# Expert products in column strips of 32, tokens turned on VectorE, output weights in a ring

**Profiler page.** One profiled execution on the slowest core, in us unless ns is written; L12 is line 12 of the kernel. 1 busy time (PEld: TensorE's weight loads), 2 busy tenths in 40 slices (PEclk: granted clock), 3 DMA queues, 4 the chain that ended last, 5 costly groups with the idle time before them and its releaser, 6 DMA issues.

```text
span 394.0 us, 12071 instructions
## 1 busy us (share of the span) xinstructions
PE 362.0 (92%) x3881; PEld 173.4 (44%) x3882; DVE 250.5 (64%) x699; ACT 300.9 (76%) x524; POOL 190.5 (48%) x291
## 2 busy tenths in 40 slices
PE   4797999995699999999999999999999999995995
PEld 4476434222245545454545454545454553431333
DVE  7996865860077724884278724885268835775585
ACT  1556997996288887888788888888788889897580
POOL 8436107777734543454345433543345333777700
PEclk9989999999699999999999999999999999999799
DMA  5576996241233414334252423334143202234101
GB/s 160 126 199 171 289 331 227 89 155 53 73 117 89 127 55 117 95 104 113 58 138 84 126 56 101 112 79 138 45 134 95 70 22 72 80 86 109 48 13 55
DMA packets 47489, 43.47 MB, mean 110 GB/s; under 512 B 5862, under 2 KB 41254, under 8 KB 47310
## 3 DMA queue, kind: packets, MB, share of 16 engines
q1 hardware_dynamic: 44493, 38.16, 33.7%
q0 software_dynamic: 2048, 4.20, 3.6%
q10 hardware_dynamic: 912, 0.66, 0.6%
HBM read 31.09 MB, written 12.10 MB: 110 GB/s over the span
## 4 chain that ended last, share of the span: by engine, by line
PE 66%; POOL 14%; DVE 8%; issue 6%; ACT 4%; POOLq 0%; ACTq 0%; DVEq 0%
PE ps L1398 23%; PE ps L1308 20%; PE ps L1340 11%; POOL xslot_dram L636 8%; PE ps L1354 6%; POOL xn_cols L684 6%; ACT probs L778 3%; DVE xn L846 2%; PE ps L1212 2%; PE ps L1329 1%; POOL v_aug L612 1%; DVE st L824 1%; DVE probs L903 1%; DVE ps L957 1%; DVE absmax L909 1%
## 5 line engine op out<-in xcount | busy, mean ns | idle before, releaser
L778 ACT ACTIVATE probs<-ps 128x512 f32<-128x512 f32 x384 | 205.2, 606 | 36.7 <-DVE ps L957 27.9
L1398 PE MATMUL ps<-q_aug,k_aug 128*32 128x512 bf16 x2048 | 160.3, 386 | 4.6 <-issue 0.6
L1308 PE MATMUL ps<-probs,v_aug 128*32 128x512 f32 x1024 | 134.9, 605 | 13.0 <-POOL v_aug L612 12.3
L957 DVE SCALAR_TENSOR_TENSOR ps<-ps,ndelta,toep 128x256 f32<-128x256 f32 (+2 forms) x160 | 74.7, 513 | 48.3 <-PE ps L1398 47.9
L1398 PEld LDWEIGHTS ps<-q_aug,k_aug 128*32 128x32 bf16 x2048 | 46.1, 96 | 124.8 <-ACT probs L778 69.1
L782 ACT ACTIVATE probs<-ps 128x1024 f32<-128x1024 f32 x64 | 64.3, 1026 | 27.9 <-PE ps L1398 27.8
L957 DVE SCALAR_TENSOR_TENSOR ps<-ps,toep 128x384 f32<-128x384 f32 (+2 forms) x160 | 65.6, 451 | 27.8 <-PE ps L1398 27.5
L650 POOL TENSOR_TENSOR room<-room,gv_sb 128x256 f32<-128x256 f32 x39 | 29.1, 746 | 62.8 <-ACT room L786 62.8
L1308 PEld LDWEIGHTS ps<-probs,v_aug 128*32 128x32 f32 x1024 | 31.3, 111 | 37.4 <-issue 12.7
L612 POOL TENSOR_TENSOR v_aug<-v_all,bv_sb 128x32 f32<-128x32 f32 (+1 forms) x64 | 14.7, 254 | 63.9 <-PE ps L1308 62.0
L1340 PE MATMUL ps<-room,w_ring 128*128 128x128 f32 x312 | 45.2, 288 | 0.0
(11 more groups left out here) (139 smaller groups left out, 241.4 us busy)
## 6 DMA issues: line engine op xcount, KB each, us to landing
w_ring<-in_w_t SPq DMA_DIRECT2D x39, 256.0 KB, 2.8
q_aug<-parts_dram SPq DMA_DIRECT2D x144, 32.0 KB
k_aug<-parts_dram SPq DMA_DIRECT2D x48, 96.0 KB
toep<-ext_dram SPq DMA_DIRECT2D x4, 768.0 KB, 8.3
parts_dram<-room SPq DMA_DIRECT2D x8, 384.0 KB, 3.0
yslot_dram<-ytok SPq DMA_DIRECT2D x43, 64.0 KB
xslot_dram<-hid SPq DMA_DIRECT2D x1, 2496.0 KB, 11.2
room<-xslot_dram SPq DMA_DIRECT2D x39, 64.0 KB, 2.2
```

The source lines that it names most:

```text
L778: act.activation(p[:, j2 * CHUNK:(j2 + 1) * CHUNK], ps[:, 2 * (h % 2) + j2, :], ACT.Exp, scale=QSCALE).then_inc(probs_ready, 1)
L957: last = dve.scalar_tensor_tensor(s, s, less, table, ALU.add, ALU.add)
L1308: last = mm(ps[32 * h:32 * h + VROW, PV_BANKS[c], :], v_aug[:, j, h, :], probs[:, (g % 2) * HG + h, j2 * CHUNK:(j2 + 1) * CHUNK], start=(j ...
L1398: last = mm(ps[strip:strip + 32, 2 * (h % 2) + j2, :], k_aug[:, h, j * P + strip:j * P + strip + 32], q_aug[:, h, c * CHUNK:(c + 1) * CHUN ...
```

**Timings so far.**

| what | value |
|---|---|
| time, median of 3 runs | 393.68 us (393.11 to 394.6) |
| profiled execution | 395.94 us, span 394.0 us |
| TensorE busy | 362.0 us (92%) |
| TensorE weight load busy | 173.4 us (44%) |
| VectorE busy | 250.5 us (64%) |
| ScalarE busy | 300.9 us (76%) |
| GpSimd busy | 190.5 us (48%) |
| DMA queue of SyncE and ScalarE (q1) | 44493 packets, 38.16 MB, 33.7% of 16 engines |
| expert tiles, attention steps | 39, 64 |
| start of one output product to the next (201.50 to 207.11) | 5.61 us |
| three DMA issues in a row on SyncE | 1.20 us |

**Reference program.**

```python
xn = _layernorm(x)
x = x + attn(xn) + moe(xn)

def attn(x):                               # x @ W_qkv + b_qkv -> q, k, v
    scores = jnp.einsum('bihd,bjhd->bhij', q, k) / jnp.sqrt(jnp.float32(D_K))
    scores = scores + jnp.transpose(rel_bias[clip(i - j + 128, 0, 256)], (2, 0, 1))[None]
    out = jnp.einsum('bhij,bjhd->bihd', jax.nn.softmax(scores, axis=-1), v)
    return out.reshape(B, S, D) @ W_out + b_out

def moe(x):                                # per token the two best experts, softmax weights
    g = jnp.einsum('th,efh->etf', xt, W1) + b1[:, None, :]
    v = jnp.einsum('th,efh->etf', xt, W2) + b2[:, None, :]
    h = jax.nn.silu(g) * v
    eo = jnp.einsum('etf,ehf->eth', h, W3) + b3[:, None, :]
    return jnp.einsum('eth,te->th', eo, comb)
```

**Patch.** The expert products are issued as four matmuls of 32 stationary columns each, to the four column strips of the array, in place of one of 128. Tokens are loaded in four DMAs that put 32x32 blocks in transposed block order, and VectorE's transpose of 32x32 blocks, which replaces the turn on TensorE and the copy from PSUM, completes the turn. Output weights and bias rows are loaded for each tile into rings of four, with the expert's number read on SyncE; TensorE no longer reads expert numbers.

```diff
@@ -171,8 +171,8 @@
         wqkv_sb = sb("wqkv_sb", [P, 3 * D])
         wg_sb = sb("wg_sb", [P, EXPERTS])
         w12_ring = sb("w12_ring", [P, RING, GV])
-        w3_sb = sb("w3_sb", [P, EXPERTS, FT, D])
-        b3_sb = sb("b3_sb", [P, EXPERTS, D], BF16)
+        w3_ring = sb("w3_ring", [P, RING, FT, D])
+        b3_ring = sb("b3_ring", [P, RING, D], BF16)
         bqk_sb = sb("bqk_sb", [P, 2])
         bv_sb = sb("bv_sb", [P, D])
         bo_sb = sb("bo_sb", [P, D])
...
@@ -456,10 +456,6 @@
             sp.dma_start(xslot_dram.rearrange("(t p) d -> p t d", p=P), zero_row).then_inc(slots_clear, 16)
             for hg in range(1, NHG):
                 load_toep(hg * HG, (hg + 1) * HG, ld_toep_rest)
-            sp.dma_start(w3_sb[:], w3_t).then_inc(ld_w, 16)
-            sp.wait_ge(b3_stored, 16)
-            sp.wait_ge(b3_clear, 1)
-            sp.dma_start(b3_sb[0:PARTS, :, :], b3_dram).then_inc(ld_b3, 16)
             sp.wait_ge(y_saved, 1)
             for r in range(RING):
...
@@ -480,18 +476,32 @@
             def load_tokens(m, r):
 
-                sp.dma_start(xtok[:, r, :], xslot_dram[ds(m * P, P), :]).then_inc(tok_loaded[r], 16)
+                rows = xslot_dram[ds(m * P, P), :]
+                for b in range(P // 32):
+                    sp.dma_start(xtok[32 * b:32 * (b + 1), r, :].rearrange("j (a i) -> j a i", i=32),
+                                 rows[:, 32 * b:32 * (b + 1)].rearrange("(a j) i -> j a i", j=32)).then_inc(tok_loaded[r], 16)
             def load_weights(m, r):
                 e = sp.value_load(expert_i[0:1, ds(m, 1)], min_val=0, max_val=EXPERTS - 1)
                 sp.dma_start(w12_ring[:, r, :], w12_t[ds(e, 1), :, :].rearrange("e p f -> (e p) f")).then_inc(w12_loaded[r], 16)
+
+            def load_output_weights(m, r):
+
+                e = sp.value_load(expert_i[0:1, ds(m, 1)], min_val=0, max_val=EXPERTS - 1)
+                if going(m, RING):
+
+                    sp.wait_ge(y_done, m - RING + 1)
+                sp.dma_start(w3_ring[:, r, :, :], w3_t[:, ds(e, 1), :, :].rearrange("p e f d -> p (e f) d")).then_inc(w3_loaded[r], 16)
+                sp.dma_start(b3_ring[0:PARTS, r, :], b3_dram[:, ds(e, 1), :].rearrange("a e d -> a (e d)")).then_inc(w3_loaded[r], 16)
             def step(it, g):
                 m = tile_of(it, g)
                 if isinstance(m, int) and m == -3:
                     sp.wait_ge(experts_ready, 1)
+                    sp.wait_ge(b3_stored, 16)
+                    sp.wait_ge(b3_clear, 1)
                     for r in range(RING - 1):
                         load_weights(r, r)
                 if isinstance(m, int) and m == -2:
...
@@ -509,6 +519,8 @@
                             sp.wait_ge(gv_ready, m)
                         load_weights(m + RING - 1, buffer_of(g, 1 - RING, RING))
+                if going(m, -1):
+                    load_output_weights(m + 1, buffer_of(g, -1, RING))
                 if going(m, DRAIN):
                     r = buffer_of(g, DRAIN, RING)
...
@@ -622,7 +634,7 @@
             for jp in range(PAIRS):
                 place_v(0, jp)
 
-            pool.memset(b3_sb[:].rearrange("p e f -> p (e f)").bitcast(F32), 0.0).then_inc(b3_clear, 1)
+            pool.memset(b3_ring[:].rearrange("p r d -> p (r d)").bitcast(F32), 0.0).then_inc(b3_clear, 1)
             pool.wait_ge(b3_ready, 3)
             pool.tensor_tensor(b3_p[:, 2, :], b3_r[:], b3_p[:, 1, :], ALU.subtract).then_inc(b3_ready, 1)
 
...
@@ -1059,10 +1071,14 @@
                 dve.tensor_tensor(dst, o_tok[:, :, 0:DK], o_rcp[:].unsqueeze(2).broadcast_to([P, CHUNK // 32, DK]),
                                   ALU.mult).then_inc(o_normed, 1)
 
-            def save_tile(m, g):
-
-                dve.wait_ge(tile_turned, m + 1)
-                dve.tensor_copy(xT[:, buffer_of(g, 0, 2), :], ps_xT).then_inc(tile_saved, 1)
+            def turn_tile(m, g):
+
+                r = buffer_of(g, 0, RING)
+                dve.wait_ge(tok_loaded[r], 16 * (P // 32) * (m // RING + 1))
+                if going(m, 2):
+
+                    dve.wait_ge(gv_ready, m - 1)
+                dve.transpose(xT[:, buffer_of(g, 0, 2), :], xtok[:, r, :]).then_inc(tile_turned, 1)
             def save_gv(m, g):
 
...
@@ -1118,7 +1134,7 @@
                 if 0 in between:
                     between[0]()
                 if going(m, 0):
-                    save_tile(m, g)
+                    turn_tile(m, g)
                 if going(m, DRAIN):
                     save_y(m, g)
                 near(it, g, 1)
...
@@ -1319,45 +1335,36 @@
                     last = mm(ps_b12[:, f * ETILES:(f + 1) * ETILES], b123_sb[:, f * P:(f + 1) * P], tile_hot[:, 1, :], start=True, stop=True)
                 last.then_inc(b12_ready, 1)
 
-            def turn_tile(m, g):
+            def expert_in(m, g):
                 r = buffer_of(g, 0, RING)
-                pe.wait_ge(tok_loaded[r], 16 * (m // RING + 1))
-                if going(m, 3):
-
-                    pe.wait_ge(y_saved, m - 1)
-                nc.tensor.transpose(ps_xT, xtok[:, r, :], ident).then_inc(tile_turned, 1)
-
-            def expert_in(m, g):
-
-                r = buffer_of(g, 0, RING)
-                pe.wait_ge(tile_saved, m + 1)
+                pe.wait_ge(tile_turned, m + 1)
                 pe.wait_ge(w12_loaded[r], 16 * (m // RING + 1))
                 if going(m, 1):
                     pe.wait_ge(gv_saved, m)
                 for f in range(GV // P):
-                    last = mm(ps[:, GV_BANK, f * P:(f + 1) * P], w12_ring[:, r, f * P:(f + 1) * P],
-                              xT[:, buffer_of(g, 0, 2), :], start=True, stop=True)
+                    for strip in range(0, P, 32):
+                        last = mm(ps[strip:strip + 32, GV_BANK, f * P:(f + 1) * P], w12_ring[:, r, f * P + strip:f * P + strip + 32],
+                                  xT[:, buffer_of(g, 0, 2), :], start=True, stop=True, tile_position=(0, strip))
                 last.then_inc(gv_ready, 1)
 
-            def expert_out(m, g, e):
-
+            def expert_out(m, g):
+
+                r = buffer_of(g, DRAIN, RING)
+                pe.wait_ge(w3_loaded[r], 32 * ((m - DRAIN) // RING + 1))
                 pe.wait_ge(hid_ready, m - 1)
                 if going(m, 3):
                     pe.wait_ge(y_saved, m - 1)
-                if going(m, 1):
-
-                    pe.wait_ge(tile_saved, m)
                 for f in range(FT):
-                    mm(ps_y, hid[:, buffer_of(g, 2, 2), f * P:(f + 1) * P], w3_sb[:, ds(e, 1), f, :].rearrange("p e d -> p (e d)"),
-                       start=(f == 0), stop=False)
-                mm(ps_y, twos[:], b3_sb[:, ds(e, 1), :].rearrange("p e f -> p (e f)"), start=False, stop=True).then_inc(y_done, 1)
-
-            def expert_of(m):
-
-                return pe.value_load(expert_i[0:1, ds(m, 1)], min_val=0, max_val=EXPERTS - 1)
+                    for strip in range(0, P, 32):
+                        mm(ps_y[strip:strip + 32, :], hid[:, buffer_of(g, 2, 2), f * P + strip:f * P + strip + 32],
+                           w3_ring[:, r, f, :], start=(f == 0), stop=False, tile_position=(0, strip))
+                for strip in range(0, P, 32):
+                    last = mm(ps_y[strip:strip + 32, :], twos[:, 0:32], b3_ring[:, r, :],
+                              start=False, stop=True, tile_position=(0, strip))
+                last.then_inc(y_done, 1)
             def project_heads(k, piece=0, pieces=1):
 
...
@@ -1370,24 +1377,16 @@
                     last = mm(ps[:, PROJ_BANKS[(k + piece) % 2], t * D:(t + 1) * D], oT[:, at:at + P], wo_sb[:], start=True, stop=True)
                 last.then_inc(proj_ready, 1)
 
-            experts = {}
-
             def step(it, g, first=0):
                 c, jp = g // PAIRS, g % PAIRS
                 pit, pg = (it, g - 1) if g else (it - 1, GROUPS - 1)
                 m = tile_of(it, g)
                 if isinstance(m, int) and m == 0:
-                    pe.wait_ge(experts_ready, 1)
-
                     pe.wait_ge(b12_saved, 1)
-                    pe.wait_ge(ld_w, 16)
-                    pe.wait_ge(ld_b3, 16)
                 if c == 0 and jp % 2 == 0:
                     pe.wait_ge(k_loaded[jp // 2], (it + 1) * 16 * K_DMAS)
                 if jp == 0:
                     pe.wait_ge(q_loaded[c], (it + 1) * 16 * Q_DMAS)
-                if g == 0 and going(m, 2):
-                    experts[g] = expert_of(m - 2)
                 for h in range(HG):
                     for j2 in range(2):
                         if not (first == 2 and h < 2):
...
@@ -1401,9 +1400,7 @@
                     if first == 2:
                         keep_warm(WARM_UP_FIRST, WARM_BANKS[1])
                     if h == 0 and going(m, 2):
-                        expert_out(m, g, experts[g])
-                    if h == 0 and going(m, 0):
-                        turn_tile(m, g)
+                        expert_out(m, g)
                     if h == 2 and going(m, 0):
```

(11 more changed lines are left out.)

**After the run.** New time over old: 1.178, so slower.

| | before | after |
|---|---|---|
| time, median | 393.39 us (392.56 to 394.6, 4 runs) | 463.44 us (462.5 to 464.21, 4 runs) |
| ratio | | 1.178, 95% interval 1.174 to 1.182 |
| profiled execution, span | 395.94 us, 394.0 us | 463.62 us, 461.8 us |
| TensorE, ScalarE busy | 92%, 76% | 80%, 65% |
| packets of q1 and their share of 16 engines' span | 44493, 33.7% | 67041, 34.2% |

What follows compares the result with a forecast made beforehand. TensorE was taken to set the pace: 5.61 - 2.04 + 1.35 = 4.92 us a step, taken as 5.0 us beside ScalarE and SyncE. Saving 0.6 us x 39 tiles = 23 us gave 371 us, range 359 to 399.

Steps and rivals of the forecast that it cites:

- a gain of 23 us: Whole kernel: a step falls from 5.61 to 5.0 us, 0.6 us saved on each of 39 tiles; faster given 0.74.
- TensorE sets the pace before the change, at 5.61 us a step: Where the change acts: TensorE busy in 50.00 of 50.00 us, 5.61 us for two key blocks and one expert tile.
- TensorE's expert work from 2.04 to 1.35 us a step: TensorE: 2.04 us of products, bias and turn removed, 1.35 us of strips and bias put back, step 4.92 us.
- SyncE issues 11.5 transfers a step at about 0.4 us each, 4.6 us: SyncE's queue: 11.5 transfers a step instead of 6.5, at about 0.4 us each, 4.6 us.
- three queues near one pace: TensorE at 4.92, ScalarE at 4.7 and SyncE at 4.6 us a step would jostle, so 5.0 us was taken.
- the strongest way to a slower kernel: TensorE's instruction rate: 52 passes 55 ns apart, 2.86 against 2.04 us, 32 us more, 425 us; slower overall 0.21.
- VectorE's turn replaces a copy of the same size: VectorE: its turn of the tokens takes the place of an equally large copy.
- The rival that came true: SyncE's issues, given only as 4.6 us a step near TensorE's 4.92 us, with no chance of their own.

**Why the prediction was wrong.**

The kernel became 70 us slower where a gain of 23 us was forecast, and the main cause is SyncE. It issues every DMA of the loop in order, and the change more than doubled what it does for an expert tile: 2.4 us a step before, 5.5 to 6.1 us after, to which come 12.3 us of query and key loads and 2.95 us for the way back per round of eight steps. That is 61.3 us a round, with not one wait for another engine or a transfer in it, where the kernel before, with TensorE at its limit, needed 44.9 us. With one token DMA in place of four, moving the same number of packets and bytes for the tile (it reads the first 32 features of each row four times, so the experts compute on other numbers), the kernel fell from 463.4 to 393.4 us; with the register read of the output weights taken away as well it took 371.4 us.

Point by point:

- That TensorE sets the pace before the change, at 5.61 us a step: right; SyncE waited for other engines there for 13.1 us of every round.
- That the change brings TensorE's expert work from 2.04 to 1.35 us a step: right. Input products 0.87 us (0.86 forecast), output product 0.43 us (0.43), bias 0.06 us (0.055). The input strips alone, put on the kernel before, took 381.0 us against 394.4.
- That SyncE issues 11.5 transfers a step at about 0.4 us each, 4.6 us: this is the step that failed. The count is right, the cost of SyncE's step was 7.66 us (61.3 / 8). The 0.4 us was taken from three issues of one loop that follow one another with nothing between. An ordinary step of the changed kernel is made of 3.3 us for its eight issues, 0.99 us and 0.76 us for the two reads of the expert's number with the address arithmetic behind them (298.06 to 299.05 and 299.40 to 300.16 in SyncE's timeline), and 0.5 us between the rest: 5.54 us (296.19 to 301.73). The mean of the eight steps is 5.76, key and query loads add 1.54 and the way back of the loop 0.37. The reads could be seen before the change too: SyncE's input-weight load began 0.85 to 1.04 us after the token load ended, in steps in which SyncE waited for nothing.
- That TensorE, ScalarE and SyncE, three queues near one pace, end at 5.0 us a step: wrong by SyncE's term alone. With the right cost SyncE is the slowest of the three by more than 2 us: 61.3 against 44.9 us a round is 2.06 us a step and 80 us over 39 tiles, as an estimate. Measured were 70 us, of which the 32 tiles of the loop have 65.9. With SyncE relieved (one token DMA and one register read a step) TensorE did those 32 tiles at 5.08 us each (122.30 to 284.93) and the kernel took 371.4 us, against the forecast's 371: TensorE's side of the sum holds, though that the two times agree to under 1 us, with steps of 5.08 and not 5.0 us, is partly luck.
- That the strongest way to a slower kernel is the rate at which TensorE takes short strips, 55 ns apart and 425 us: the wrong rival. With the products 128 wide again the changed kernel took 463.6 us, and with SyncE relieved TensorE ran a step with strips in 4.81 us. The rival that came true stood in the text as a term of 4.6 us, without a case in which it would be larger than TensorE's 4.9.
- That VectorE's turn replaces a copy of the same size: right, 0.30 us against 0.28.

The Trainium skill, "Perfetto Trace Analysis", section "What 'DMA-bound' means", lists the issuing engine's sequencer as a limit of its own beside the DMA engines. The trace agrees: q1's share of the DMA engines stayed at 34%, and the engine that waited for nothing in four rounds was the one that issues.

Each of the two parts that load SyncE would have cost almost nothing alone. With the output weights resident again and the four token loads kept the changed kernel took 390.6 us; with the tokens loaded by one DMA and turned on TensorE again, and the ring kept, 393.0 us. SyncE's round was 44.2 and 45.6 us there, with 0.6 us and nothing of waits in it, near the old 44.9. Neither showed the gain of the strips, as TensorE had the shorter step and SyncE no slack left to let it through: the input strips alone, put on the kernel before, took 381.0 us. The parts add some 12 and 14 us to SyncE's own 32 us a round, against 13 us of waits in it. Either about fills these; both together go over by more than the length of one.

A part of the loss comes from neither issues nor reads. The way back of SyncE's loop takes 2.95 us in the changed kernel and 0.7 us in the kernel before, in those with either part undone and in the one with one token DMA. The instruction packets on q14 are 32 in the changed kernel and 16 or 17 in those. With the products 128 wide, where SyncE's program is the changed kernel's and only TensorE's is shorter, both stay (2.92 us and 32 packets). So both go with SyncE's program, the longest in these two kernels. That the longer body is fetched anew each round fits both numbers; no run varied the length of the program alone, so it was not shown as a cause by itself. It is worth at most 2.25 us of the 16.4 us a round.

What stays open: whether the strips of the output product would pay with resident weights was not tried, nor was moving some of the issues to another engine's queue.

**What to carry to other kernels.**

Before work is moved off the busiest engine, add up the in-order work of every queue that the move makes longer, and count what lies between the issues: register reads, address arithmetic and the way back of a loop, from a stretch in which that queue waits for nothing. A queue's slack hides additions until it is gone, and then each costs its full length, so two additions that are free one by one may not be free together. Where a transfer must be cut by a layout, prefer one issue of many small packets to several issues: here 512 packets in one issue cost 0.4 us of the issuing engine, and in four 1.85 us.

**What the runs showed of the hardware.**

- A DMA issue of the expert branch on SyncE took 0.30 to 0.38 us whether it moved 64 KB in 128 packets of 512 bytes (0.34 us), 16 KB in 128 packets of 128 bytes (0.32 us) or 768 bytes in three rows (0.32 us); with 512 packets of 128 bytes it took 0.39 us. The four token loads in a row mostly stood 0.50 to 0.53 us apart.
- A read of a number from SBUF into a register of SyncE with the arithmetic behind it held the queue 0.76 to 1.0 us, gap to the next issue included; taking one such read and a wait away shortened SyncE's step by 0.59 us (round of 46.0 to 41.3 us).
- The way back of SyncE's loop was 0.7 us, and 2.9 us in the two kernels with its longest program. The Trainium skill, "Runtime: NRT & Kernel Launch", section "Instruction fetch mechanics", says that a taken branch whose target is no longer in the fetched window stalls for a fetch; the doubled instruction packets agree, though no run isolates it.
- Float32 matmuls with 32 stationary columns and 128 moving columns, issued to the four column strips in turn: 32 passes in 0.87 us, 27 ns each, so four in 0.109 us, where one pass of 128 stationary columns took 0.136 us (8 in 1.09 us). Their spacing went down in proportion to the moving columns from the 108 ns of the 512-column strips (8 in 0.86 us). The Trainium skill, "TensorE: Matmul & The Clock Gate", section "Part 3: Packing small matmuls — row/col tiling", has tiles of the array run concurrently; the trace agrees, as four narrow passes took no longer than one wide one with the same moving columns.
- While TensorE waited for SyncE its granted clock was 0.88 over 260 to 310 us, where it had been 1.00 in the same stretch before.
